# An audio tower on one core: GpSimd's indirect transfers and a batch's last pair moved within the turn

## The edit

The second late pair's values move from behind the fourth q projection to behind the second one (TensorE and ScalarE both go by LATE_PAIRS). On GpSimd the six transfers of `dispatch` move from the head of the turn to behind the affine step, and the wait for their landing (`scattered`) from ahead of the late divides to ahead of the turn's own divides. On VectorE the inversion of pair 6 moves one q earlier, and that of pair 7 from behind the masks of pair 0 to ahead of the v copies.

```diff
-LATE_PAIRS = {0: PAIRS - 2, 3: PAIRS - 1}
+LATE_PAIRS = {0: PAIRS - 2, 1: PAIRS - 1}
...
             def turn(tn):
                 b = tn.b
                 first = b * PAIRS
-                if not isinstance(b, int) or b > 1:
-                    dispatch(b - 2)
                 if tn.front:
                     front_sum(b + 1)
-                if not isinstance(b, int) or b > 1:
-                    pool.wait_ge(scattered, sent(b - 1))
                 if tn.back:
                     late_divides(b - 1, lambda: pool.wait_ge(xsum_ready, b + 1) if tn.front else None)
                 if tn.front:
                     rstd(0, mv1, ve1, rstd1, b + 1)
                     front_affine(b + 1)
+                if not isinstance(b, int) or b > 1:
+                    dispatch(b - 2)
+                if tn.front:
                     rstd(1, mv2, ve2, rstd2, b + 1)
                 if tn.back:
                     rstd(2, mv3, ve3, rstd3, b)
                     pool.wait_ge(rstd_ready[2], b)
                 else:
                     pool.wait_ge(rstd_ready[1], b + 1)
+                if not isinstance(b, int) or b > 1:
+                    pool.wait_ge(scattered, sent(b - 1))
                 for p in range(PAIRS - 2):
                     divide(first + p, p)
...
                         if j == 2:
                             invert(before + PAIRS - 3, PAIRS - 3)
-                        if j == 5:
+                        if j == 4:
                             invert(before + PAIRS - 2, PAIRS - 2)
...
                     if p == 0:
+                        if not (isinstance(b, int) and b == 0):
+                            invert(n - 1, PAIRS - 1)
                         v_copies(tn)
...
                     mask(n, p)
                     if p == 0:
-                        if not (isinstance(b, int) and b == 0):
-                            invert(n - 1, PAIRS - 1)
                         for j in range(EARLY_Q, PAIRS):
                             q_low(tn, j, j + 3 + (TT if tn.front else 0))
```

## The program it belongs to

```python
h = conv_pairs(x) + conv_b + mean_of_pairs(x)          # 8 x 375 x 256
h = layernorm(h) * gamma + beta
q, k, v = heads(layernorm(h))                          # 16 q heads, 4 k/v heads, 64 wide
s = 30 * tanh(q @ k.T / 8 / 30)                        # causal, window 256
h = h + softmax(mask(s)) @ v @ Wo.T
xt = layernorm(h)
gates = top2(softmax(gelu(xt @ wg1 + bg1) @ wg2))
h = h + sum_e gates[e] * (gelu(xt @ w_in[e]) @ w_out[e])
```

## Baseline

| | |
|---|---|
| time, median of 3 runs | 843.59 us (841.31 to 846.3) |
| time of the profiled execution | 843.03 us |
| its span in the profile | 841.2 us |
| TensorE (PE) busy | 745.2 us, 89% |
| VectorE (DVE) busy | 550.4 us, 65% |
| ScalarE (ACT) busy | 475.3 us, 57% |
| GpSimd (POOL) busy | 357.6 us, 43% |
| GpSimd's share of the chain that ended last | 13% |
| TensorE's share of that chain | 43% |

### One profiled run, no edit

How to read it: one execution, slowest core, us unless ns; L and a number is a source line. 1 busy time by engine, 2 the same in 40 slices (tenths; PEclk the granted TensorE clock), 3 DMA queues, 4 the chain that set the end, 5 groups by cost and what they waited for, 6 DMA issues and landing times.

```text
span 841.2 us, 14637 instructions
## 1 busy us (share of the span) xinstructions
PE 745.2 (89%) x4176; PEld 633.4 (75%) x4177; DVE 550.4 (65%) x1541; ACT 475.3 (57%) x702; POOL 357.6 (43%) x363
## 2 busy tenths in 40 slices
PE   4899999989989998998999898887688898999982
PEld 4787887967878796787788777766477787888872
DVE  6866866865885686687478578669846644444463
ACT  3688649727863971974587387286524243444430
POOL 6233442571373256237236424214843432323453
PEclk9799999989999999999999999999989999999997
DMA  7002002101110220111111012254512223222564
GB/s 251 2 1 84 30 1 66 64 21 54 41 56 7 67 74 0 56 38 55 43 41 65 0 31 67 66 169 143 171 51 62 83 77 113 68 68 66 167 215 157
DMA packets 42182, 60.83 MB, mean 72 GB/s; under 512 B 9274, under 2 KB 26866, under 8 KB 42144
## 3 DMA queue, kind: packets, MB, share of 16 engines
q1 hardware_dynamic: 30320, 40.21, 15.9%
q0 software_dynamic: 4896, 12.35, 4.1%
q10 hardware_dynamic: 6928, 7.79, 2.8%
HBM read 43.35 MB, written 17.87 MB: 73 GB/s over the span
## 4 chain that ended last, share of the span: by engine, by line
PE 43%; issue 17%; POOL 13%; DVE 9%; DMA 8%; ACT 8%; SPq 2%; POOLq 0%; ACTq 0%; DVEq 0%
PE ps L1572 10%; PE ps L1676 10%; PE ps L1664 4%; POOL ot L707 3%; POOL expert_rows L696 3%; DMA sum_reciprocals<-rsums 3%; PE ps L1648 3%; PE ps L1649 2%; PE ps L1665 2%; PE ps L1851 2%; DMA recip<-sum_reciprocals 2%; PE ps L1852 2%; PE ps L1853 2%; PE ps L1837 2%; ACT prob L906 2%
## 5 line engine op out<-in xcount | busy, mean ns | idle before, releaser
L707 POOL TENSOR_TENSOR ot<-ring,recip 64x752 f32<-64x752 f32 x64 | 118.3, 1848 | 226.5 <-DMA recip<-sum_reciprocals 221.0
L899 ACT ACTIVATE prob<-ps 128x1488 f32<-128x1488 f32 x64 | 90.3, 1412 | 133.2 <-PE ps L1649 133.0
L1664 PE MATMUL ps<-prob,vo 128*128 128x376 f32 x256 | 105.3, 493 | 7.9 <-ACT ring L866 7.3
L1676 PE MATMUL ps<-wo_sb,ot 128*128 128x256 f32 (+1 forms) x336 | 81.9, 408 | 19.6 <-POOL ot L707 17.1
L906 ACT ACTIVATE prob<-prob 128x1488 f32<-128x1488 f32 x64 | 92.6, 1447 | 1.7
L1676 PEld LDWEIGHTS ps<-wo_sb,ot 128*128 128x128 f32 (+1 forms) x336 | 67.8, 203 | 32.1 <-DVE y_sb L1064 18.0
L1648 PE MATMUL ps<-qs,kh 128*128 128x496 f32 (+2 forms) x256 | 85.0, 355 | 4.5 <-ACT prob L899 4.5
L1175 DVE TENSOR_TENSOR prob<-prob,causal 128x256 f32<-128x256 f32 x64 | 38.8, 606 | 62.9 <-ACT prob L906 62.7
L1649 PE MATMUL ps<-qs,kl 128*128 128x496 f32 (+2 forms) x256 | 79.7, 335 | 0.0
L1851 PE MATMUL ps<-ew,fhh 128*128 x216 | 66.6, 308 | 14.8 <-DVE fhl L1498 11.9
L972 ACT ACTIVATE fhh<-ps 128x256 fp32r<-128x256 f32 x108 | 35.7, 381 | 73.7 <-PE ps L1837 73.7
(11 more groups left out here) (246 smaller groups left out, 1937.5 us busy)
## 6 DMA issues: line engine op xcount, KB each, us to landing
recip<-sum_reciprocals SPq DMA_DIRECT2D x62, 188.0 KB, 3.1
xt_rows<-expert_rows SPq DMA_DIRECT2D x54, 129.0 KB, 2.1
x_sb<-x SPq DMA_DIRECT2D x7, 512.0 KB
ew<-w_in ACTq DMA_DIRECT2D x4, 512.0 KB, 4.0
ew<-w_out ACTq DMA_DIRECT2D x4, 512.0 KB, 5.0
ew<-w_in SPq DMA_DIRECT2D x4, 512.0 KB, 4.2
ew<-w_out SPq DMA_DIRECT2D x4, 512.0 KB, 5.7
x_sb<-x SPq DMA_DIRECT2D x8, 238.0 KB
```

The lines of the kernel that those rows point to most:

```text
L707: g.tensor_tensor(ot[rows, j:j + 2, :], ring[rows, slot, :, :], recip[rows, slot // 2, :, :], ALU.mult).then_inc(normed, 1)
L899: s.activation(buf.rearrange("p (r c) -> p r c", r=3), ps[:, S_BANK:S_BANK + 3, 0:REG], ACT.Tanh, scale=SCALE / SOFTCAP).then_inc(capped, 1)
L1664: t_.matmul(dst[:, 0:QW], vo[:, 0, g, :], first, start=True, stop=False)
L1676: last = t_.matmul(general(tn, WO[t], DM)[0:rows, :], ot[:, c, t * P:t * P + rows], wo_sb[:, c, :], start=(c == 0), stop=(c == PAIRS - 1))
```

## A guess before measuring

TensorE was taken to set the pace of the attention turns. Turns 2 to 6 at +2.2 us each (+11), turn 1 perhaps 3 and turn 7 about 0 gave 858; for milder collisions it said 854 us, 840 to 863.

## On the chip

Slower: a run takes 1.8% more time than it did.

The changed kernel takes 859.22 us (median of 4 runs, 858.2 to 861.97) against 844.81 us for the kernel before (4 runs): the ratio is 1.0182, 95% interval 1.0138 to 1.0225. It is slower by some 14 us, and the interval leaves out 1. The profiled execution took 860.19 us, its span is 858.3 us.

The account below looks back on a forecast made before the run.

Parts of the forecast that it names:

- The wait goes: Output projection, turns 2 to 6: TensorE's wait for GpSimd's late divides can vanish, up to 3.4 us a turn.
- VectorE late: Ahead of the v copies: last pair's values before q2 delay q2 to q5; v copies and x transposes 3.0 us later.
- slot arithmetic: VectorE, ahead of the v copies: it filled idle time before, 371.59 to 373.50, and would now lie bare.
- Masks and divides: Pair 0's masks, ahead of q6 and q7: GpSimd's front sum and divides move onto them, costing 2.6 us a turn.
- The cause of that meeting: Masks of pair 0: turn 1, where no transfers stood in the way, already waited 1.97 us at the convolution.
- Turn 1: First attention turn: it had no wait for GpSimd to lose, and gets perhaps 3 us longer.
- Turns 2 to 6: Middle attention turns: -3.4 + 3.0 + 2.6 = +2.2 us each, +11 in all.
- Turn 7: Last turn in the forecast's sum: a change of about 0.
- The way to the other side: Late values fit ScalarE's slack, masks fall between GpSimd's operations: about 830 us; faster by over 0.5% had chance 0.14.

## Looking back

### Why the forecast direction was right, and which terms were not

The main cause: with GpSimd's six indirect transfers already moved later in the turn (the work on one batch), the last pair's values behind the second q, together with the reciprocals ahead of the v copies, cost some 32 us, and the transfers' move had won only 17. With the transfers alone the kernel takes 825.72 us (0.9799 of before), with all of the change 1.0182 of before. The 32 us come in two ways. VectorE gets its q's late, so that the first part of a turn is 3.4 us longer; and GpSimd's divides of the last two pairs then run beside the masks of the next batch's first pair, pair 0, which VectorE has to finish before the q's that the convolution waits for. With the transfers left where they were, the divides miss those masks in the middle turns, and the same values and reciprocals cost 23 us (865.73 against 842.36).

The forecast was slower, 854 us within 840 to 863, from a sum that came to 858; measured are 859.22. Step by step:

- The wait goes. It was said that TensorE's wait of up to 3.4 us a turn for GpSimd's late divides, ahead of the output projection, would vanish in turns 2 to 6. It did: 17.1 us of it before, none after. This term was too small in some turns, because the output projection behind that wait had also run at a lower granted clock: in turn 5 it took 12.3 us at 0.86, and 10.5 us at 1.00 after the change.
- VectorE late. The copies of v out of PSUM and the x transposes behind them were to come 3.0 us later, as ScalarE now copies the last pair out of PSUM before it rounds q2, the third q. The stretch from the k projection to the x transposes grew from 17.1 to 20.5 us in turn 5, so 3.4. The step held. Part of it was VectorE's slot arithmetic, which works out where the router's rows go; its 1.9 us were to lie bare. With that arithmetic moved behind q6 and q7, the x transposes came only 1.1 us sooner and the kernel was no faster, 862.84 us.
- Masks and divides. GpSimd's front sum (its sum for the next batch's convolution) and divides were to meet the masks of pair 0 and cost 2.6 us a turn. This term was mis-sized too. From the x transposes to the output projection, without the old wait, turn 5 went from 13.6 to 17.9 us: 4.3, of which 2.9 are the longer wait of the convolution's second tile for VectorE (3.11 against 0.18 us). The other 1.4 go with the granted clock, 0.90 there and 1.00 before. In turn 5 the two errors, 1.8 us of clock won back and 1.7 us of meeting not foreseen, nearly cancel; that is luck. When GpSimd waits for those masks before it divides, the stretch is 13.1 us and the kernel takes 837.67 us, 0.9951 of before instead of 1.0182.
- The cause of that meeting was put on the transfers' move alone. The move brings one divide onto the masks, which costs a wait of 2.24 us at full clock in turn 5; it is the early reciprocals that bring the second one beside it, 3.03 us in the same turn with the transfers and reciprocals moved and the values not.
- Turn 1 was given 3 us and lost 7.4. It had no wait for GpSimd to lose, so nothing stood against the two additions: its first stretch grew from 19.0 to 21.7 us, and the next from 15.2 at clock 1.00 to 19.6 at 0.83, with 3.67 us of waiting ahead of the second convolution tile (1.97 before).
- Turns 2 to 6 were given +2.2 us each, +11. Turns 2 to 5 lost 9.8 together, 2.4 each. Turn 6 lost 5.4: its output projection had run at clock 1.00 before too (10.62 us), so nothing came back there, and its convolution's stretch ran at 0.82. Turn 7 was given about 0 and got 0.5 us shorter.

So the attention got 21.9 us longer, where the sum had 14. The total still came out close, because the profiled expert work, the part behind the turns, happened to be 4.8 us shorter. That part differs by up to 5.7 us between kernels whose edits don't touch it, so the closeness of 858 and 859 is partly luck.

The way to the other side was that the late values would fit into ScalarE's slack and the masks between GpSimd's operations, at about 830 us. Neither came about: ScalarE stood idle 2.19 us in that place in turn 5, but for those very products, and two mask steps of four were caught.

On the masks, the Trainium skill, page "SBUF — State Buffer", section "Who interferes with whom", says that a VectorE instruction with two SBUF inputs contends with a GpSimd instruction that reads SBUF; its section "SBUF: two separate sides" says that the one that starts first has the shared pair of ports for the whole instruction. The traces agree: a mask step of 0.41 us took 2.00 us beside a divide and ended 0.28 us behind it, while the low parts of q, which have one input in PSUM, kept 1.11 us for two instructions when a divide ran beside them.

### What to carry to other kernels

Before work is moved forward on one engine, look at what it will run beside: an operation that was slowed in a place where nobody waited can cost several microseconds a turn where somebody does. Here one wait, so that GpSimd divides behind the masks, was worth 2.3% of the kernel. And when a change has two parts, time them apart: here one alone was worth 2%, and the other hid it.

### What the runs showed of the hardware

What was not expected is how much a wait can cost behind its end. These are turns 3 and 5 of the kernel with the transfers and the reciprocals moved and the values not, from the x transposes to the output projection (length, busy time and instructions of PE, PEld, DVE, ACT and POOL, granted TensorE clock, DMA share, GB/s):

```profile
233.90:252.80 18.90, 15.88 (x89) 14.76 (x90) 14.19 (x33) 9.95 (x12) 8.59 (x6) 0.82 0.06 21
377.50:393.80 16.30, 13.26 (x88) 12.18 (x89) 13.73 (x32) 9.89 (x12) 8.63 (x6) 1.00 0.07 24
```

TensorE waits for the same q in both, 3.02 and 3.03 us, and for nothing else that the trace shows. Behind the first wait the clock fell, behind the second it did not, and the first stretch is 2.6 us longer: that is what the clock alone cost. Of two levels, 1.2 and 2.4 GHz, a mean of 0.82 is some time spent at the lower one. In turn 6 of the changed kernel the same stretch took 19.0 us, 5.9 more than the 13.1 that it takes when GpSimd divides behind the masks, though the wait itself was 3.02.

The length of a wait did not decide it. Waits of 3.02 to 3.67 us in turns 1 to 3, 5 and 6 of the changed kernel left this stretch at 0.82 to 0.90 (in turn 4 the clock had fallen at the x transposes already, and the wait was 1.81 us). With the transfers and the values moved, and the reciprocals not, waits of 2.12 to 2.17 us left it at 0.90 in turns 2, 4 and 6, and slightly longer ones, 2.23 and 2.24 us, left it at 1.00 in turns 3 and 5. The output projection of the kernel before stood idle 3.37 us in turn 5 and ran at 0.86, and 3.33 us in turn 6 and ran at 1.00, as these two rows of its timeline show.

```profile
393.78 12.31 PE L1676 MATMUL ps<-wo_sb,ot 128*128 128x256 f32 x48 [3.37 <-POOL ot L707]
...
464.96 10.62 PE L1676 MATMUL ps<-wo_sb,ot 128*128 128x256 f32 x48 [3.33 <-POOL ot L707]
```

Which waits cost the clock stays open.
